# Routing table of an RWKV-6 + mixture-of-experts layer: one-hot matmuls replaced by scatters through DRAM

## The chip, the cores and the metric

The kernel runs on one core of a Trainium2 chip. The metric is device time in microseconds of one launch. Before the change it is 646.37 us, the median of three runs (645.12 to 648.51).

## The reference

One layer on `x` of shape (4, 1024, 256), float32: 4096 tokens of 256 channels. After a LayerNorm (`xn`) two branches read the same `xn`, and both are added to `x`.

```python
x = L0_attn_x
xn = _layernorm(x, axis=-1)
x = x + attn_ref(xn, ...) + ffn_ref(xn, ...)

# attn_ref: RWKV-6 time mixing, 4 heads of 64
x5 = x[None] + b_a[None] * miu            # b_a = previous token - token; miu: low-rank, 5 mixtures
w = td_miu + tanh(w_in @ tdA) @ tdB       # w_in .. g_in are the five mixtures x5[0] .. x5[4]
k = k_in @ Wk.T * exp(minimum(w, 0)); v = v_in @ Wv.T; r = r_in @ Wr.T
g = tanh(g_in @ Wg1) @ Wg2
y = wkv6(r, k, v, w, u)                   # S = S * exp(w_t) + k_t v_t, read with r_t (bonus u)
return groupnorm(y) * g @ Wo.T            # group norm with gamma and beta

# ffn_ref: top-1 mixture of 8 experts
probs = softmax(tokens @ Wr + br); expert = argmax(probs); max_prob = probs[expert]
out = (relu(tokens @ W1[expert] + b1[expert]) @ W2[expert] + b2[expert]) * max_prob
```

## The kernel before

Each of the five engines has its program written out by hand in its own function (`tensor_program`, `vector_program`, `scalar_program`, `gpsimd_program`, `sync_program`). An engine runs its instructions in that order and waits on semaphores; there is no planner. Below, VectorE is DVE in the profile, ScalarE ACT, GpSimd POOL and SyncE SP.

**Setup (0 to about 66 us).** Eight groups of 512 tokens are normalised, transposed, multiplied by the low-rank `A`, and give the expert logits. The normalised rows are kept in DRAM (`xn_d`), the low-rank codes too (`cd_d`). SP issues these DMAs one after the other behind the loads of inputs and weights.

**Attention.** The work is cut into 16 units: `u` is a pair of sequences (0, 1), `c` a chunk of 128 tokens (0 to 7). A unit goes through five mixtures (`mixed`, then `added`), decay, key, value, receptance and gate. Each mixture needs `ba`, the difference between a token and the one before it, made by POOL in `difference(u, c)`. Then a doubling scheme within the chunk follows: PE `level` or `block`, VectorE `level` (a masked copy) and `grow` (products in R, K and D at L938, L939 and L940). Last come the read-out and the update of the state, the group norm (`variance` on VectorE, `deviation` on POOL, `normed` and `affine` on VectorE), the gate (`gated`, L995) and the output. Units (0,0) and (1,0) run in a prologue; after that `half(h)` interleaves the end of one unit, the levels of the next, the start of a third, and up to three tiles of experts.

**Experts.** The 4096 tokens are sorted by expert into 39 tiles of 128 places (`FT` = 39). Each expert begins on a new tile, and places that no token takes are empty. `slots` gives each token its place: `slot` holds 128 * tile + row, for 128 partitions x 32 groups of tokens (`NT` = 32). The tiles need the inverse of this, `of_row[row, tile, :]`: the number of the token's row in `xn_d` (0 if the place is empty) and its probability. It is read by `rows_of_tiles`, in the first half, which makes `src_row` and `dst_row`; by the bias of a tile (`last_bias`, ACT); and by `expert_out`. A tile's tokens are then gathered from `xn_d` by an indirect DMA (`tokens`, L1429), and its results are added into `out` by another (`expert_rows`, L1443).

**How the inverse is made before.** VectorE compares each tile number with 0 to 38 (L840), giving `at_tile`, of 128 x 32 x 39. POOL multiplies that by the probabilities (L1491) and by the row numbers (L1493). VectorE compares each row in its tile with 0 to 127 (`at_rows`, L844, four times 8 groups). PE sums over the 128 partitions in 64 matmuls (`table`, L328; 32 groups, each of which the chip runs as two), 16 ahead of `level(0, 0, 6)` and 48 behind `receptance(1, 0)`. VectorE copies the sum out of PSUM (L848). `at_tile` and `at_row` lie in the memory of `w2`. So SP loads the experts' second weights (`W2`, 8 DMAs of 512 KB, L1592) only when the last of these matmuls is done.

**Order on the queues around the change.** POOL: `difference(1, 0)`, two products, `difference(0, 1)`, `deviation(0, 0)`, the zeros of `aT1` (L1497), `half(0)`, which has `difference(1, 1)` and the gathers of tiles 0 and 1. SP: loads of `W1`, `codes(0, 1)`, then, as soon as the experts of the tiles are known (semaphore `ex`), `bias(0)`, nine copies of `x` to `out`, `W2`, `half(0)`. VectorE in `half(0)`: ..., `levels(1, 0, 5)`, `rows_of_tiles`, `added(0, 1, 4)`, `gated(0, 0)`, `levels(1, 0, 6)`.

Of the kernel before, what the change touches and what calls it, by code (L numbers as in the profile page):

```python
# [6 lines left out]
F32 = mybir.dt.float32  # L7
F32R = mybir.dt.float32r
I32 = mybir.dt.int32
# [79 lines left out]
def program(nc, io):  # L89
    with ExitStack() as ctx:  # L90
        def sb(name, shape, dt=F32):
# [21 lines left out]
        placef = sb("placef", [P, 2, NT])  # L113

        src_row = sb("src_row", [P, FT], I32)
        dst_row = sb("dst_row", [P, FT], I32)
# [45 lines left out]
        xn_d = nc.dram_tensor("xn_d", [1 + TOK, C], F32, kind="Internal").ap()  # L162

        cd_d = nc.dram_tensor("cd_d", [2 * LORA, CODES], F32, kind="Internal").ap()

# [5 lines left out]

            "step exp cnt slot att ohp inv back srow drow ex "

# [34 lines left out]
        xxb = [D[:, u, :].rearrange("p (c n) -> p c n", c=CC) for u in range(2)]  # L208

        at_row = w2[:, 0:NT * P].rearrange("p (t n) -> p t n", n=P)  # L210
        at_tile = w2[:, NT * P:NT * (P + 2 * FT)].rearrange("p (t f) -> p t f", f=2 * FT)
        xtok = w2[:, 0:NT * C].rearrange("p (n c) -> p n c", n=NT)
# [69 lines left out]
        def tensor_program(pe):  # L282
# [34 lines left out]
            def counts():  # L317
# [3 lines left out]
                pe.matmul(L[1][:, NT * E:2 * NT * E], con[:, ONE:ONE + P], oh, start=True, stop=True).then_inc(s["cnt"])  # L321

            def table(g):

                pe.wait_ge(s["att"], 3)
                pe.wait_ge(s["ohp"], g + 1)
                for t in range(8 * g, 8 * g + 8):
                    i1 = pe.matmul(Y[:, 0:2 * FT], at_row[:, t, :], at_tile[:, t, :], start=(t == 0), stop=(t == NT - 1))  # L328
                if g == 3:
                    i1.then_inc(s["inv"])  # L330

# [146 lines left out]
            def read_out(u, c, b):  # L478
                q = seq(u, c)
                if b == 0:  # L480
                    if c == NCH - 1:
                        pe.wait_ge(s["gr"], NGROW * (q + 1))
                    pe.wait_ge(s["spread"], q + 1)
                    pe.wait_ge(s["v"], q + 1)
                    if q > 1:
                        pe.wait_ge(s["S_new"], q - 1)
                    if q:
                        pe.wait_ge(s["zc"], q)
                    else:
                        pe.wait_ge(s["z_pool"], 4)  # L490
                        pe.wait_ge(s["back"], 1)
# [169 lines left out]
            mixed(1, 0, 4)  # L661
            table(0)
            level(0, 0, 6)
            receptance(1, 0)
            for g in range(1, 4):
                table(g)
            block(0, 0)
# [35 lines left out]
        def vector_program(dve):  # L703
# [124 lines left out]
            def places_of_tiles():  # L828

                dve.wait_ge(s["slot"], 1)  # L830
                dve.tensor_scalar(place[:, 0, :], slot[:, :], 7, None, ALU.logical_shift_right).then_inc(s["slot"])
                dve.tensor_scalar(place[:, 1, :], slot[:, :], P - 1, None, ALU.bitwise_and).then_inc(s["slot"])
                dve.wait_ge(s["slot"], 3)
                dve.tensor_copy(placef[:, :, :], place[:, :, :]).then_inc(s["slot"])

                dve.wait_ge(s["slot"], 4)
                dve.wait_ge(s["xk"], 16 * (NJ + 1))
                dve.wait_ge(s["tr"], NJ)
                iota = rout[:, IOTA:IOTA + FT].rearrange("p (o f) -> p o f", o=1).broadcast_to([P, NT, FT])
                dve.tensor_tensor(at_tile[:, :, 0:FT], iota, bcast(placef[:, 0, :], FT), ALU.is_equal).then_inc(s["att"])  # L840

            def at_rows(g):
                iota = rout[:, IOTA:IOTA + P].rearrange("p (o n) -> p o n", o=1).broadcast_to([P, 8, P])
                dve.tensor_tensor(at_row[:, 8 * g:8 * g + 8, :], iota, bcast(placef[:, 1, 8 * g:8 * g + 8], P), ALU.is_equal).then_inc(s["ohp"])  # L844

            def table():
                dve.wait_ge(s["inv"], 1)
                dve.tensor_copy(of_row[:, :, :], Y[:, 0:2 * FT].rearrange("p (x f) -> p f x", x=2)).then_inc(s["back"])  # L848

            def rows_of_tiles():  # L850

                dve.wait_ge(s["back"], 1)
                dve.tensor_copy(src_row[:, :], of_row[:, :, 0]).then_inc(s["srow"])
# [235 lines left out]
            levels(0, 0, 2)  # L1089
            at_rows(0)  # L1090
            mixed(1, 0, 1)
            added(1, 0, 1)
            levels(0, 0, 3)
            at_rows(1)
            mixed(1, 0, 2)
            added(1, 0, 2)
            levels(0, 0, 4)
            at_rows(2)
            experts_of_tiles()
# [3 lines left out]
            levels(0, 0, 5)  # L1103
            at_rows(3)
            mixed(1, 0, 4)
            added(1, 0, 4)
            levels(0, 0, 6)
            grow(0, 0, 64, 6)
            table()
            for h in range(NU - 2):  # L1110
# [23 lines left out]
        def scalar_program(act):  # L1134
# [128 lines left out]
            def last_bias(f):  # L1263

                act.wait_ge(s[f"b2{f % 2}"], 16 * (f // 2 + 1))
                if f == 0:
                    act.wait_ge(s["back"], 1)
                act.activation(b2t[:, f % 2, :], b2t[:, f % 2, :], ACT.Copy, scale=of_row[:, f, 1:2]).then_inc(s["bp"])
# [133 lines left out]
        def gpsimd_program(pool):  # L1402
# [85 lines left out]

            pool.wait_ge(s["att"], 1)
            to = at_tile[:, :, 0:FT]  # L1490
# [23 lines left out]
        def sync_program(sp):  # L1514
# [67 lines left out]
            codes(0, 1)  # L1582
            sp.wait_ge(s["ex"], 1)
            bias(0)
# [4 lines left out]
            sp.dma_start(io["out"][TOK:TOK + P, :], io["x"][0:P, :]).then_inc(s["out"], 16)  # L1589
            sp.wait_ge(s["inv"], 1)  # L1590
            for e in range(E):
                sp.dma_start(w2[:, e * HC * C:(e + 1) * HC * C].rearrange("p (c n) -> p c n", c=HC),  # L1592
                             io["W2"][e].rearrange("(c p) n -> p c n", p=P)).then_inc(s["ew2"], 16)
            for h in range(NU - 2):
# [61 lines left out]
```

## Time and profile before

| | |
|---|---|
| median of 3 runs | 646.37 us |
| the profiled execution, its whole time | 645.12 us |
| its span, first to last instruction | 643.8 us |
| busy: PE / DVE / ACT / POOL | 573.7 / 440.9 / 280.6 / 193.5 us |
| instructions | 19310 |
| mean granted clock of TensorE | 0.954 of full speed |

The profile was taken on one execution. Times in it are counted from the first instruction. "Busy" leaves out waiting and the issuing of DMAs by SP; on POOL the making of a DMA's descriptors is shown as an instruction (DMA_INDIRECT, DMA_DIRECT2D), and the transfer itself runs on. A group of rows names the line, the engine, the operation, output and inputs by tile name, and the count. A number in brackets at the end of a row of a timeline is how long the engine was idle before, and what released it. 1.00 of the granted clock is 2.4 GHz, 0.50 is 1.2 GHz.

### The profile page before, as it was taken

The page shows a single profiled execution, that of the slowest core. Times are in us where ns is not written, and L with a number is a line of the kernel's source. Part 1 is how long each engine was busy: PE and PEld are TensorE (multiplying, and loading weights), DVE is VectorE, ACT ScalarE, POOL GpSimd, SP SyncE. Part 2 cuts the span into 40 slices and gives each one's busy share as a digit, 9 for nine tenths or more (in the row PEclk, how much of TensorE's full clock was granted, in tenths as well). Part 3 has the DMA queues.
Part 4 walks back from the last instruction along what each step waited for, and adds up shares of the span by engine and source line. Part 5 has one row for each costly group of instructions (what it writes and reads, how often), then busy time and mean ns, then how long its engine had stood idle before and what let it go on. Part 6 is the DMA issues. An engine that isn't in the chain of part 4 may idle for free.

```text
span 643.8 us, 19310 instructions
## 1 busy us (share of the span) xinstructions
PE 573.7 (89%) x7666; PEld 490.5 (76%) x7666; DVE 440.9 (68%) x1094; ACT 280.6 (44%) x596; POOL 193.5 (30%) x147
## 2 busy tenths in 40 slices
PE   2799365987899999999999999999999999999795
PEld 1789353975789898989888779898778888787583
DVE  5685578687867767676768685858585768685422
ACT  3576110133354545545453436353446363535341
POOL 4120011003134333342524232333323343323323
PEclk9889685998999999999999999999999999999988
DMA  9998790695133324243342415142414243221322
GB/s 283 221 286 224 196 259 1 227 315 107 25 68 60 75 49 85 44 85 50 62 73 45 79 25 92 35 86 43 83 26 92 42 87 48 32 37 32 61 35 33
DMA packets 60762, 61.31 MB, mean 95 GB/s; under 512 B 5137, under 2 KB 55058, under 8 KB 60530
## 3 DMA queue, kind: packets, MB, share of 16 engines
q1 hardware_dynamic: 47858, 45.27, 27.1%
q0 software_dynamic: 11840, 14.42, 14.9%
q8 instruction: 62, 1.02, 0.6%
q10 hardware_dynamic: 976, 0.38, 0.2%
q14 instruction: 26, 0.21, 0.1%
HBM read 41.32 MB, written 23.07 MB: 100 GB/s over the span
## 4 chain that ended last, share of the span: by engine, by line
PE 74%; DVE 11%; SPq 5%; issue 4%; DMA 3%; POOL 1%; ACT 0%; DVEq 0%; ACTq 0%; POOLq 0%
PE F L571 11%; PE F L563 10%; PE LL L451 7%; PE G L383 7%; PE YB L540 4%; PE G L352 4%; PE G L399 4%; PE YB L496 4%; PE YB L494 2%; PE YB L521 2%; PE YB L525 2%; SPq L1562 2%; PE G L414 2%; DVE mix L886 2%; PE YB L313 2%
## 5 line engine op out<-in xcount | busy, mean ns | idle before, releaser
L1443 POOL DMA_INDIRECT out<-ys,dst_row x39 | 65.5, 1679 | 205.5 <-DVE ys L1002 193.2
L886 DVE SCALAR_TENSOR_TENSOR mix<-G,vec,ba 128x256 f32<-128x256 f32 x160 | 69.6, 477 | 15.9 <-PE G L352 15.3
L922 DVE COPY_PREDICATED AP_<-msk,LL 128x256 f32<-128x256 uint32 x96 | 51.1, 532 | 41.3 <-PE LL L451 39.2
L563 PEld LDWEIGHTS F<-xsT,w1s 128*128 128x128 f32 x624 | 73.7, 192 | 7.3 <-issue 5.4
L571 PE MATMUL F<-w,hsT 128*128 x312 | 78.0, 394 | 0.8 <-ACT hsT L1294 0.8
L563 PE MATMUL F<-xsT,w1s 128*128 128x128 f32 x624 | 78.1, 278 | 0.7 <-ACT xsT L1276 0.7
L1294 ACT ACTIVATE hsT<-F,b1c 128x128 f32<-128x128 f32 x156 | 44.6, 368 | 67.4 <-PE F L563 67.4
L451 PEld LDWEIGHTS LL<-R,K 64*64 64x64 f32 x2560 | 46.6, 138 | 28.9 <-issue 20.9
L938 DVE TENSOR_TENSOR R<-R,D 128x256 f32<-128x256 f32 x112 | 50.1, 447 | 25.7 <-issue 19.0
L451 PE MATMUL LL<-R,K 64*64 64x32 f32 x2560 | 55.1, 225 | 13.3 <-DVE D L940 13.3
L571 PEld LDWEIGHTS F<-w,hsT 128*128 128x128 f32 x312 | 58.2, 193 | 10.1 <-issue 1.4
L894 DVE TENSOR_TENSOR mix<-mix,xnT 128x512 f32<-128x512 f32 x80 | 55.3, 691 | 2.2
L1429 POOL DMA_INDIRECT xs<-xn_d,src_row x39 | 44.3, 1135 | 32.1 <-PE F L552 18.3
L1276 ACT ACTIVATE xsT<-F 128x256 f32<-128x256 f32 x39 | 15.0, 383 | 80.8 <-PE F L552 80.8
L352 PE MATMUL G<-cd,bst 128*128 128x256 f32 x160 | 41.4, 348 | 9.5 <-issue 6.2
L1002 DVE SCALAR_TENSOR_TENSOR ys<-F,of_row,b2t 128x256 f32<-128x256 f32 x39 | 18.8, 483 | 44.1 <-PE F L571 43.1
L939 DVE TENSOR_TENSOR K<-K,D 128x256 f32<-128x256 f32 x112 | 48.8, 436 | 0.0
L1421 POOL TENSOR_TENSOR gn<-gn,small 128x8 f32<-128x8 f32 x16 | 26.8, 1674 | 62.8 <-DVE gn L975 60.4
L1287 ACT ACTIVATE w1s<-w 128x1024 f32 x39 | 41.6, 1067 | 3.2 <-issue 2.9
L352 PEld LDWEIGHTS G<-cd,bst 128*128 128x128 f32 x160 | 26.0, 197 | 14.0 <-issue 6.3
L1417 POOL TENSOR_TENSOR ba<-xnT 128x512 f32<-128x512 f32 x16 | 17.4, 1088 | 61.9 <-DVE mix L886 61.7
L383 PE MATMUL G<-mix,wk 128*128 128x256 f32 x128 | 33.1, 405 | 3.2 <-ACT D L1188 3.2
(151 smaller groups left out, 1096.0 us busy)
## 6 DMA issues: line engine op xcount, KB each, us to landing
cd<-cd_d SPq DMA_DIRECT2D x32, 320.0 KB, 6.1
w<-in_W SPq DMA_DIRECT2D x16, 512.0 KB, 8.7
cd_d<-cd SPq DMA_DIRECT2D x32, 160.0 KB, 3.4
b2t<-in_b SPq DMA_DIRECT2D x39, 128.0 KB
w<-in_x SPq DMA_DIRECT2D x8, 512.0 KB, 9.7
xn_d<-w SPq DMA_DIRECT2D x8, 512.0 KB
out<-in_x SPq DMA_DIRECT2D x8, 512.0 KB, 8.9
out<-res POOLq DMA_DIRECT2D x16, 256.0 KB, 4.4
```

The source lines that it names most:

```text
L352: i1 = pe.matmul(bk[:, cc * UN:(cc + 1) * UN], bst[:, n, cc * P:(cc + 1) * P], cd[:, u, n, :].bitcast(F32R), start=True, stop=True)
L383: i1 = pe.matmul(bank(u, c, name)[:, co * UN:(co + 1) * UN], w[:, cc, co * P:(co + 1) * P], mixed_in(u, c, n, cc), start=(cc == 0), stop=( ...
L451: i1 = pe.matmul(pairs[at, (h * CC + cc) * UB + b, 0:LEAF // 2], K[rows, u, cc, b, at], now, start=True, stop=True, tile_position=(HEAD * ...
L563: i1 = pe.matmul(FB[:, k * P:(k + 1) * P], w1s[:, cc, k, :], xsT[:, cc, :], start=(cc == 0), stop=(cc == 1))
L571: i1 = pe.matmul(FB[:, 0:C], hsT[:, k, :], w2[:, bass.ds(number[f] * (HC * C) + k * C, C)], start=(k == 0), stop=(k == HC - 1))
L886: i1 = dve.scalar_tensor_tensor(mixed_in(u, c, n, cc), bk[:, cc * UN:(cc + 1) * UN], cvec(LAM + CC * n, cc), ba[:, cc, :, :].rearrange("p ...
L894: dve.tensor_tensor(buf, buf, xunit(u, c, 1), ALU.add).then_inc(s["x"])
L922: dve.copy_predicated(to, m, now.rearrange("p g (n t) -> p g n t", t=B)).then_inc(s["a"])
L938: dve.tensor_tensor(r2, r2, bcast(tt[:, :, 0], B), ALU.mult)
L939: dve.tensor_tensor(k2, k2, bcast(tt[:, :, 1], B), ALU.mult)
L1294: i1 = act.activation(hsT[:, k, :], FB[:, k * P:(k + 1) * P], ACT.Relu, bias=b1c[:, bass.ds(number[f] * HC + k, 1)])
L1443: pool.indirect_dma_start(io["out"], bass.IndirectOffsetOnAxis(dst_row[:, f:f + 1], 0), ys[:, f % 2, :], None, compute_op=ALU.add).then_in ...
```

## The change

The inverse is made by writing into DRAM. A table `tile_d` of 4992 entries of 8 bytes, one for each place, is zeroed by one DMA of SP in the setup. VectorE copies each token's row number and probability side by side (`kept_of`) and makes `entry` = row * 39 + tile. POOL then issues 32 indirect DMAs, one for each group of 128 tokens, that write the 8 bytes of each token to its entry; the difference for (0, 1) stands behind the 19th and the deviation of (0, 0) behind the 29th. When all have landed POOL reads the table back into `of_row`. The 64 matmuls, the five comparisons, the two products and the copy out of PSUM are gone, and `w2` is free earlier: SP issues the loads of `W2` behind `codes(0, 1)`, ahead of the wait for `ex`.

```diff
+        entry = sb("entry", [P, NT], I32)
+        kept_of = sb("kept_of", [P, NT, 2])
+        tile_d = nc.dram_tensor("tile_d", [P * FT, 2], F32, kind="Internal").ap()
...
-            def table(g):
-                pe.wait_ge(s["att"], 3)
-                pe.wait_ge(s["ohp"], g + 1)
-                for t in range(8 * g, 8 * g + 8):
-                    i1 = pe.matmul(Y[:, 0:2 * FT], at_row[:, t, :], at_tile[:, t, :], start=(t == 0), stop=(t == NT - 1))
...
             mixed(1, 0, 4)
-            table(0)
             level(0, 0, 6)
             receptance(1, 0)
-            for g in range(1, 4):
-                table(g)
             block(0, 0)
...
             def places_of_tiles():
+                dve.tensor_copy(kept_of[:, :, 0], rout[:, ROW:ROW + NT])
+                dve.tensor_copy(kept_of[:, :, 1], prob[:, :]).then_inc(s["ent"])
                 dve.wait_ge(s["slot"], 1)
...
                 dve.wait_ge(s["slot"], 4)
-                dve.wait_ge(s["xk"], 16 * (NJ + 1))
-                dve.wait_ge(s["tr"], NJ)
-                dve.tensor_tensor(at_tile[:, :, 0:FT], iota, bcast(placef[:, 0, :], FT), ALU.is_equal).then_inc(s["att"])
-            def at_rows(g):
-                dve.tensor_tensor(at_row[:, 8 * g:8 * g + 8, :], iota, bcast(placef[:, 1, 8 * g:8 * g + 8], P), ALU.is_equal).then_inc(s["ohp"])
-            def table():
-                dve.wait_ge(s["inv"], 1)
-                dve.tensor_copy(of_row[:, :, :], Y[:, 0:2 * FT].rearrange("p (x f) -> p f x", x=2)).then_inc(s["back"])
+                dve.scalar_tensor_tensor(entry[:, :], placef[:, 1, :], float(FT), placef[:, 0, :], ALU.mult, ALU.add).then_inc(s["ent"])
             def rows_of_tiles():
-                dve.wait_ge(s["back"], 1)
+                dve.wait_ge(s["back"], 16)
...
             difference(1, 0)
-            pool.wait_ge(s["att"], 1)
-            pool.tensor_tensor(at_tile[:, :, FT:2 * FT], to, bcast(prob[:, :], FT), ALU.mult).then_inc(s["att"])
-            pool.wait_ge(s["att"], 2)
-            pool.tensor_tensor(to, to, bcast(rout[:, ROW:ROW + NT], FT), ALU.mult).then_inc(s["att"])
-            difference(0, 1)
-            deviation(0, 0)
+            pool.wait_ge(s["ent"], 2)
+            pool.wait_ge(s["tz"], 16)
+            for t in range(NT):
+                pool.indirect_dma_start(tile_d, bass.IndirectOffsetOnAxis(entry[:, t:t + 1], 0), kept_of[:, t, :], None).then_inc(s["kept"], 16)
+                if t == 18:
+                    difference(0, 1)
+                elif t == 28:
+                    deviation(0, 0)
+            pool.wait_ge(s["kept"], 16 * NT)
+            pool.dma_start(of_row[:, :, :], tile_d.rearrange("(p f) o -> p f o", f=FT)).then_inc(s["back"], 16)
             pool.wait_ge(s["ex"], 1)
             pool.memset(aT1, 0.0).then_inc(s["z_pool"])
...
             sp.dma_start(xn_d[0:1, :], hsT[0:1, 0:CC, :]).then_inc(s["xk"], 16)
+            sp.dma_start(tile_d.rearrange("(p f) o -> p (f o)", f=FT), hsT[:, 0:1, 0:2 * FT]).then_inc(s["tz"], 16)
...
             codes(0, 1)
+            sp.wait_ge(s["xk"], 16 * (NJ + 1))
+            sp.wait_ge(s["tr"], NJ)
+            for e in range(E):
+                sp.dma_start(w2[:, e * HC * C:(e + 1) * HC * C]..., io["W2"][e]...).then_inc(s["ew2"], 16)
             sp.wait_ge(s["ex"], 1)
             bias(0)
...
-            sp.wait_ge(s["inv"], 1)
-            for e in range(E):
-                sp.dma_start(w2[:, e * HC * C:(e + 1) * HC * C]..., io["W2"][e]...).then_inc(s["ew2"], 16)
```

`bias` of tile 0 (ACT) waits for the read-back in the same way, and `read_out(0, 0, 0)` (PE) no longer waits for `back`.

## Rows read from the trace of the kernel before

**Rows 1.** The page's first part: busy us, share of the span, instructions.

```profile
PE 573.7 (89%) x7666; PEld 490.5 (76%) x7666; DVE 440.9 (68%) x1094; ACT 280.6 (44%) x596; POOL 193.5 (30%) x147
```

**Rows 2.** The chain that ended last, pieces in order: start us, us, what.

```profile
28.20 0.34 SPq L1564
...
118.73 1.74 PE YB L328 x16
...
123.00 5.32 PE YB L328 x48
...
179.70 1.92 PE F L571 x8
```

**Rows 3.** Timeline of DVE, 84 to 165: start us, us, what, idle before.

```profile
92.87 0.20 DVE L834 CAST placef<-place 128x64 f32<-128x64 int32 x1
93.10 1.46 DVE L840 TENSOR_TENSOR w<-AT,placef 128x1248 f32<-128x1248 f32 x1
...
97.52 2.52 DVE L939 TENSOR_TENSOR K<-K,D 128x256 f32<-128x256 f32 x1
...
129.04 0.42 DVE L938 TENSOR_TENSOR R<-R,D 128x256 f32<-128x256 f32 x1 [5.81 <-PE LL L464]
...
130.82 0.88 DVE L886 SCALAR_TENSOR_TENSOR mix<-G,vec,ba 128x256 f32<-128x256 f32 x2 [0.79 <-PE G L352]
...
145.69 0.17 DVE L975 TENSOR_SCALAR gn<-gn 128x8 f32<-128x8 f32 x1
...
153.25 0.18 DVE L853 CAST src_row<-of_row 128x39 int32<-128x39 f32 x1
...
153.69 0.68 DVE L894 TENSOR_TENSOR mix<-mix,xnT 128x512 f32<-128x512 f32 x1
155.48 0.69 DVE L995 TENSOR_TENSOR z<-yn,YB 128x512 f32<-128x512 f32 x1 [1.11 <-PE YB L525]
```

**Rows 4.** Busy time by stretch: us, engines' busy us (instructions), PEclk, DMA share, GB/s.

```profile
101.00:112.00 11.00, 5.07 (x110) 4.21 (x106) 8.74 (x18) 0.63 (x2) 0.00 (x0) 0.50 0.01 1
```

**Rows 5.** Timeline of POOL, 60 to 200.

```profile
94.64 2.68 POOL L1491 TENSOR_TENSOR w<-w,prob 128x1248 f32<-128x1248 f32 x1 [3.97 <-DVE w L840]
...
120.99 1.55 POOL L1417 TENSOR_TENSOR ba<-xnT 128x512 f32<-128x512 f32 x1 [21.23 <-DVE mix L886]
145.94 1.64 POOL L1421 TENSOR_TENSOR gn<-gn,small 128x8 f32<-128x8 f32 x1 [23.41 <-DVE gn L975]
...
153.73 1.73 POOL L1429 DMA_INDIRECT xs<-xn_d,src_row  x1 [3.53 <-DVE src_row L853]
155.76 0.99 POOL L1429 DMA_INDIRECT xs<-xn_d,src_row  x1 [0.30 <-issue]
```

**Rows 6.** Groups over the span: count, busy us, mean ns, idle before.

```profile
L1443 POOL DMA_INDIRECT out<-ys,dst_row x39 | 65.5, 1679 | 205.5 <-DVE ys L1002 193.2 <-DMA out<-res 7.6 <-issue 4.7
...
L939 DVE TENSOR_TENSOR K<-K,D 128x256 f32<-128x256 f32 x112 | 48.8, 436 | 0.0
...
L1429 POOL DMA_INDIRECT xs<-xn_d,src_row x39 | 44.3, 1135 | 32.1 <-PE F L552 18.3 <-issue 10.3 <-DVE src_row L853 3.5
...
L844 DVE TENSOR_TENSOR w<-AT,placef 128x1024 f32<-128x1024 f32 x4 | 4.9, 1221 | 0.0
```

**Rows 7.** Timeline of PE, 84 to 165.

```profile
153.67 1.74 PE L525 MATMUL YB<-wg,tg 32*32 32x256 f32 x16
```

**Rows 8.** L1429: durations in ns, then its landings; last, the landings of L1443.

```profile
L1429 POOL DMA_INDIRECT xs<-xn_d,src_row x39: 986/1038/1729, 153.7 to 605.3; - x39
...
DMA to landing us min/median/max: 2.8/4.0/7.3
...
DMA to landing us min/median/max: 3.7/5.0/6.8
```

**Rows 9.** DMA issues: what, queue, count, KB each, median us to landing.

```profile
out<-res POOLq DMA_DIRECT2D x16, 256.0 KB, 4.4
```

**Rows 10.** Timeline of SP's queue.

```profile
116.80 0.38 SPq L1537 DMA_DIRECT2D b2t<-in_b  x1
...
128.34 10.85 SPq L1592 DMA_DIRECT2D w<-in_W  x8
```

More of the change, by code:

```diff
@@ L170, in program @@
             "ls bst wvc ew1 ew2 "
-            "step exp cnt slot att ohp inv back srow drow ex "
+            "step exp cnt slot ent tz kept back srow drow ex "
             "cr0 cr1 "
@@ L208, in program @@
         xxb = [D[:, u, :].rearrange("p (c n) -> p c n", c=CC) for u in range(2)]
-        at_row = w2[:, 0:NT * P].rearrange("p (t n) -> p t n", n=P)
-        at_tile = w2[:, NT * P:NT * (P + 2 * FT)].rearrange("p (t f) -> p t f", f=2 * FT)
         xtok = w2[:, 0:NT * C].rearrange("p (n c) -> p n c", n=NT)
@@ L321, in counts @@
                 pe.matmul(L[1][:, NT * E:2 * NT * E], con[:, ONE:ONE + P], oh, start=True, stop=True).then_inc(s["cnt"])
-            def table(g):
-                pe.wait_ge(s["att"], 3)
-                pe.wait_ge(s["ohp"], g + 1)
-                for t in range(8 * g, 8 * g + 8):
-                    i1 = pe.matmul(Y[:, 0:2 * FT], at_row[:, t, :], at_tile[:, t, :], start=(t == 0), stop=(t == NT - 1))
-                if g == 3:
-                    i1.then_inc(s["inv"])
             def mixed(u, c, n):
@@ L490, in read_out @@
                         pe.wait_ge(s["z_pool"], 4)
-                        pe.wait_ge(s["back"], 1)
                 for cc in range(CC):
@@ L1089, in vector_program @@
             levels(0, 0, 2)
-            at_rows(0)
             mixed(1, 0, 1)
@@ L1093, in vector_program @@
             levels(0, 0, 3)
-            at_rows(1)
             mixed(1, 0, 2)
@@ L1097, in vector_program @@
             levels(0, 0, 4)
-            at_rows(2)
             experts_of_tiles()
@@ L1103, in vector_program @@
             levels(0, 0, 5)
-            at_rows(3)
             mixed(1, 0, 4)
@@ L1108, in vector_program @@
             grow(0, 0, 64, 6)
-            table()
             for h in range(NU - 2):
@@ L1266, in last_bias @@
                 if f == 0:
-                    act.wait_ge(s["back"], 1)
+                    act.wait_ge(s["back"], 16)
                 act.activation(b2t[:, f % 2, :], b2t[:, f % 2, :], ACT.Copy, scale=of_row[:, f, 1:2]).then_inc(s["bp"])
@@ L1487, in gpsimd_program @@
             difference(1, 0)
-            pool.wait_ge(s["att"], 1)
-            to = at_tile[:, :, 0:FT]
-            pool.tensor_tensor(at_tile[:, :, FT:2 * FT], to, bcast(prob[:, :], FT), ALU.mult).then_inc(s["att"])
-            pool.wait_ge(s["att"], 2)
-            pool.tensor_tensor(to, to, bcast(rout[:, ROW:ROW + NT], FT), ALU.mult).then_inc(s["att"])
-            difference(0, 1)
-            deviation(0, 0)
+            pool.wait_ge(s["ent"], 2)
[8 more added lines that the diff above has]
+            pool.dma_start(of_row[:, :, :], tile_d.rearrange("(p f) o -> p f o", f=FT)).then_inc(s["back"], 16)
             pool.wait_ge(s["ex"], 1)
@@ L1582, in sync_program @@
             codes(0, 1)
+            sp.wait_ge(s["xk"], 16 * (NJ + 1))
+            sp.wait_ge(s["tr"], NJ)
+            for e in range(E):
+                sp.dma_start(w2[:, e * HC * C:(e + 1) * HC * C].rearrange("p (c n) -> p c n", c=HC),
+                             io["W2"][e].rearrange("(c p) n -> p c n", p=P)).then_inc(s["ew2"], 16)
             sp.wait_ge(s["ex"], 1)
@@ L1589, in sync_program @@
             sp.dma_start(io["out"][TOK:TOK + P, :], io["x"][0:P, :]).then_inc(s["out"], 16)
-            sp.wait_ge(s["inv"], 1)
-            for e in range(E):
-                sp.dma_start(w2[:, e * HC * C:(e + 1) * HC * C].rearrange("p (c n) -> p c n", c=HC),
-                             io["W2"][e].rearrange("(c p) n -> p c n", p=P)).then_inc(s["ew2"], 16)
             for h in range(NU - 2):
```

2 lines of the change are left out of this document (removed).

## The prediction

> **What bounds the kernel now.** The engine table comes first [rows 1]: PE is busy for 573.7 of 643.8 us, POOL for 193.5. From about 160 us on PE hardly stops, and the change touches nothing there; so what counts is the stretch before it, from 93 us, where the expert routing ends, to 154 us, where its result is first read. The chain of waits is read next [rows 2]: it runs through the last 48 matmuls of the table, `table(1)` to `table(3)`, 5.32 us without a gap. VectorE confirms it [rows 3]: its next product at 129.04 waited 5.81 us. VectorE is the other bound of the stretch: it works 8.74 of the 11 us from 101 to 112 [rows 4]. POOL is nearly idle here [rows 5]: the first of two products at 94.64, a difference at 120.99 that waited 21.23 us, the deviation at 145.94, then its first token gathers.
>
> **What goes.** VectorE loses the comparison L840 (1.46 us) and four of L844 (4.9 us) [rows 3, 6]. It loses the slowdown by POOL's products too: K's product at 97.52 took 2.52 us [rows 3] against a mean of 0.44 [rows 6], 2.1 us more. It gains two copies and one small operation; placef's cast takes 0.20 [rows 3], so 0.5 us together. PE loses 64 matmuls, 7.1 us: 1.74 for the first sixteen and 5.32 for the others [rows 2]. VectorE is thus some 8 us shorter before mixture 0 of unit (0,1), which now starts at 130.82 [rows 3]; with PE's 7.1 us gone as well I put the moment at which both engines would be ready for it at 119 to 121.
>
> **What comes, on POOL.** 32 indirect DMAs in a row, 128 indices each, with the difference behind the 19th and the deviation behind the 29th. The trace has no plain scatter. The nearest rows are the 39 token gathers, 128 indices each too: mean 1135 ns, from 986 to 1729 [rows 6, 8]; two of them in a row stand 0.30 us apart [rows 5]. The 39 scatters of expert rows take 1679 ns on average, but they add into `out`, and the adding needs the old row beside the new one, work that neither a gather nor a plain scatter has. So one of the new ones costs between 1.29 us (0.99 + 0.30) and 1.98 (1.68 + 0.30); I take the gathers' mean, 1.14 + 0.30 = 1.44, since number of indices and bytes without adding are nearest to them. The 8 bytes per index instead of 1 KB don't enter, as the span on POOL is the making of the list and not the transfer.
>
> The steps: the slots' cast ends near 93.1 [rows 3], with the 0.5 us added POOL starts at 93.6.
> - 19 scatters, 27.4 us: 121.0. The difference needs the last mixture of (1,0), before the change done at 120.99 and now earlier, so it doesn't wait. With 1.4 and a gap of 0.3 it ends at 122.7.
> - Mixture 0 of (0,1) reads it. It starts at 122.7 and not at 130.82: 8.1 us earlier, 2 to 3 us after everything else is ready.
> - 10 scatters, 14.4 us: 137.1. The variance ends 15.04 us behind mixture 0 (145.86 less 130.82 [rows 3]), at 137.7. So the deviation starts at once, and its 1.65 us [rows 5] end at 139.4, as soon after the variance as before.
> - 3 scatters, 4.3 us: 143.7. The last one's issue starts at 142.6. From issue to landing a gather takes 4.0 (2.8 to 7.3) [rows 8]: 146.6. The DMAs landed long before don't matter.
> - The table is read back, 128 rows of 312 bytes. Nearest are the gathers, at least 2.8, and the attention rows from POOL, 4.4 [rows 8, 9]; I take 3.5: 150.1.
> - On VectorE `rows_of_tiles` is queued ahead of the fifth sum of (0,1) and of the gated product (L995), and both wait with it. Before, it started at 153.25 and L995 waited 1.11 us for the gate matmuls that end at 155.41 [rows 3, 7]. So lateness up to 154.3 costs nothing. All 8.1 us of the earlier start would bring `rows_of_tiles` to 145.1; it waits 5 us there, PE runs out of work behind the gate matmuls, and 154.3 less 150.1 leaves 4.2 us.
>
> Behind that nothing gives the 4.2 back: the first gathers start just behind the row numbers, as before, and PE asks for the first tile only in the next half.
>
> **The other edits.** The zeroing of the DRAM table is one more DMA on SP between L1564 and the first kept rows. That part of SP's queue is in the chain that ended last [rows 2], one issue there costs 0.34 us and the next stands right behind it. I charge 0.4 us in full (bounds 0 and 0.5). W2's eight loads go ahead of the bias and of the eight copies x to out: they move from 128.34 to about 88. On SP bias 0 and these copies stand behind them; in the trace the loads take 10.85 us to issue [rows 10], so SP is through at about 99, while the expert numbers let bias 0 go at 116.80 [rows 10], less some 8. Nothing is late by it. The earlier arrival gains nothing either: the first matmul on W2 is at 179.70 [rows 2]. The code loads for unit (1,1), which stood behind W2, start earlier; nothing in the chain waited for them. What the load does beside the scatters is only to make their landings slower; the last three land at a time when both big streams are over. `read_out` loses its wait for the copy of the table, which was never the last. The zeros of aT1 move behind the read-back's issue, to about 148; the first to need them is ACT's block (1,0), which comes behind L995 at 155.48 [rows 3], so 7 us of cover are left.
>
> The clock: from 101 to 112 the granted clock is 0.50, the 1.2 GHz level, with PE busy for 5.07 of 11 us [rows 4]. Both levels could last a bit longer or shorter; I put 0 on it, within 1 us to either side.
>
> Sum against the profiled execution: 645.12 - 4.2 + 0.4 = 641.3. This execution was the fastest of the three shown; their median is 646.37, 1.25 more. Set on the median, the forecast is 642.6.
>
> **Rivals.** Everything hangs on the pitch of the scatters: 0.1 us more costs 2.2 us at the end while the variance comes later than the 29th scatter (19 and 3 of them count), and 3.2 us beyond.
>
> (a) The difference and the read-back come sooner. With the shortest gather throughout (1.29) the difference ends at 119.8, mixture 0 is bound by VectorE and PE at 120, the variance ends at 135, the last scatter starts at 139.6, lands 2.8 later and is read back in 3: 145.4. Gain 154.3 - 145.4 = 8.9, less 0.4: 637.9 on the median. For it: many gathers took 0.99. Against: the stretch is one in which VectorE seldom rests [rows 4].
>
> (b) VectorE holds POOL back. The gather at 153.73 ran beside the sum of 128x512 at 153.69 and took 1.73 us; the next, beside L995, 0.99 [rows 3, 5]. If half of the scatters meet such an operation, the pitch is 1.29 + 0.37 = 1.66, a third of them 1.54. At 1.6: difference at 125.7, ten scatters to 141.7, deviation to 143.4, last issue 146.9, landed 150.9, read back 154.4. The gain is gone: 154.4 against 154.3, and with 0.4 for SP 646.9. For it: from 93 to 120 VectorE is rarely idle, and POOL's products and K's product did collide. Against: the mean over all 39 gathers, most of which ran beside VectorE's work too, is 1.135.
> The Trainium skill (SBUF — State Buffer, the box on "DVE blocks DMA" and "Who interferes with whom") says that descriptors of POOL's DMAs can't be written while VectorE holds the port pair that both share, which two-port copies do. It adds that an operation of VectorE with two SBUF inputs holds only the reading side. By the rule in its hard form every such sum would block a scatter for its whole length, which is (b); the gather of 1.73 us agrees with that, and the 0.99 of the next too.
>
> (c) Slower: a scatter costs what the adding one costs, 1.98 us. Then the difference ends at 132.9 and mixture 0 is 2.1 us later than before the change; ten scatters end at 152.7 with the variance long done, the deviation at 154.4, the last issue at 158.6, landed with that row's 5.0 [rows 8] at 163.6 and read back at 167.1. VectorE waits in `rows_of_tiles` with PE behind it, 12.8 us beyond 154.3: 659.6 on the median. The point from which it is slower is a pitch of about 1.6. Against it: the adding explains 1.68 against 1.14.
>
> **How the numbers follow.** Forecast 0.44, (a) 0.16, (b) 0.28, (c) 0.12. Within 0.5% (3.2 us), which is about what a measurement of this kernel can tell from none, lies between 643.1 and 649.6. The forecast has its own range from 640 to 645 (pitch 1.33 to 1.52): 0.32 of its 0.44 count as faster, the rest as same. (a) is faster; of (b) 0.17 are same and 0.09 slower, 0.02 faster; (c) is slower. Faster 0.50, same 0.29, slower 0.21. The range for 8 in 10: from 637.9, which is (a), to 653, which leaves out (c) and no more; the likeliest case's own is 640 to 645.
>
> **What would show it.** In the changed kernel: 32 scatters on POOL of about 1.1 us each with 0.3 between; the difference near 121 and mixture 0 on VectorE released by it near 122.7; the deviation without delay behind the variance; a wait of VectorE of some 5 us ahead of the cast to src_row, released by a DMA, near 150; PE's gap behind the gate matmuls; no L328, L840 or L844, and K's product near 97 at 0.42 us. If scatters average above 1.3 us, the forecast is wrong toward (b) or (c); if VectorE doesn't wait at src_row, toward (a).

## The result, and the profile after

The changed kernel takes 668.32 us (median, 666.41 to 670.31) against 646.88 for the kernel before on the same chip: a ratio of 1.034 [1.030, 1.038], 21.4 us slower. The forecast of 642.6 was wrong in size and in sign. The profiled execution took 671.27, its span is 670.0 against 643.8.

The chain of waits is read first (start, length, what held the end back):

```profile
97.08 6.82 another core or an unknown queue
...
106.28 14.77 another core or an unknown queue
...
137.52 8.39 issue
...
170.52 3.66 DMA tile_d<-kept_of,entry
174.47 2.07 DMA of_row<-tile_d
176.57 0.52 DVE src_row L832
```

Where the chain of before ran through `table` [rows 2], three stretches of 6.8, 14.8 and 8.4 us now have no instruction in them, and for two of them the profile knows no releaser. There is one core, so "another core" only says that the signal that ended the wait isn't explained. POOL's timeline says what it did meanwhile (start, us, what, idle before and releaser):

```profile
93.54 1.37 POOL L1466 DMA_INDIRECT tile_d<-kept_of,entry  x1 [2.97 <-DVE entry L827]
95.21 1.21 POOL L1466 DMA_INDIRECT tile_d<-kept_of,entry  x1 [0.30 <-issue]
96.72 0.96 POOL L1466 DMA_INDIRECT tile_d<-kept_of,entry  x1 [0.30 <-issue]
...
116.97 0.96 POOL L1466 DMA_INDIRECT tile_d<-kept_of,entry  x1 [0.30 <-issue]
132.69 1.54 POOL L1391 TENSOR_TENSOR ba<-xnT 128x512 f32<-128x512 f32 x1 [14.76 <-DVE mix L865]
134.39 0.99 POOL L1466 DMA_INDIRECT tile_d<-kept_of,entry  x1 [0.16 <-issue]
...
145.92 0.96 POOL L1466 DMA_INDIRECT tile_d<-kept_of,entry  x1 [0.30 <-issue]
166.05 1.67 POOL L1395 TENSOR_TENSOR gn<-gn,small 128x8 f32<-128x8 f32 x1 [19.18 <-DVE gn L954]
...
170.52 1.32 POOL L1466 DMA_INDIRECT tile_d<-kept_of,entry  x1 [0.30 <-issue]
174.47 0.59 POOL L1472 DMA_DIRECT2D of_row<-tile_d  x1 [2.63 <-DMA tile_d<-kept_of,entry]
```

The scatters start at 93.54, where they were expected, and are cheaper than expected: 0.96 us and 0.30 between, a pitch of 1.27 instead of 1.44. The first 19 are done at 117.9. But the difference does not follow: POOL waits 14.76 us for a mixture of VectorE, and 19.18 for the variance. POOL isn't late, the others are. Their timelines show why. PE (the last column as above):

```profile
97.84 1.08 PE L444 MATMUL LL<-R,K 64*64 64x32 f32 x32
98.85 1.12 PE L356 MATMUL G<-mix,tdA 128*64 128x128 f32 x8
106.26 0.80 PE L345 MATMUL G<-cd,bst 128*128 128x256 f32 x2 [6.29 <-issue]
106.99 1.06 PE L444 MATMUL LL<-R,K 64*64 64x32 f32 x27
108.87 0.32 PE L444 MATMUL LL<-R,K 64*64 64x32 f32 x2 [0.82 <-issue]
110.31 0.28 PE L444 MATMUL LL<-R,K 64*64 64x32 f32 x1 [1.13 <-issue]
111.01 0.30 PE L444 MATMUL LL<-R,K 64*64 64x32 f32 x1 [0.41 <-issue]
112.41 0.21 PE L444 MATMUL LL<-R,K 64*64 64x32 f32 x1 [1.10 <-issue]
123.23 1.13 PE L369 MATMUL G<-tw,tdB 64*64 64x128 f32 x16 [10.61 <-DVE mix L865]
...
136.65 0.43 PE L411 MATMUL G<-mix,wg 128*32 128x64 f32 x16
137.01 0.51 PE L345 MATMUL G<-cd,bst 128*128 128x256 f32 x2
145.91 0.80 PE L345 MATMUL G<-cd,bst 128*128 128x256 f32 x2 [8.39 <-issue]
```

VectorE and ScalarE:

```profile
95.48 0.41 DVE L918 TENSOR_TENSOR K<-K,D 128x256 f32<-128x256 f32 x1
...
103.92 0.72 DVE L901 COPY_PREDICATED AP_<-msk,LL 128x256 f32<-128x256 uint32 x1 [6.19 <-remote]
...
121.07 0.43 DVE L901 COPY_PREDICATED AP_<-msk,LL 128x256 f32<-128x256 uint32 x1 [14.14 <-remote]
...
146.14 0.88 DVE L865 SCALAR_TENSOR_TENSOR mix<-G,vec,ba 128x256 f32<-128x256 f32 x2 [8.54 <-issue]
```

```profile
110.30 0.28 ACT L1154 ACTIVATE tw<-G 128x128 f32<-128x128 f32 x1 [13.23 <-remote]
...
145.42 0.44 ACT L1185 ACTIVATE tg<-G 128x320 f32<-128x320 f32 x1 [6.92 <-remote]
```

Read them in pairs. The matmuls of L444 end at 98.9; VectorE's masked copy needs only those and starts at 103.92. The matmuls of L356 end at 99.97; ScalarE's `tw` needs only them and starts at 110.30. The next L444 group needs nothing further once it has begun, yet its last five matmuls come out in four pieces until 112.6, and the copy behind it starts at 121.07, 8.5 us later. The third stall takes a detour: the mixture matmul at 145.91 waits for ScalarE's `tg`, which waits for PE's own L411, done at 137.1. Each time PE's work is done and its signal comes 5 to 10 us late, or PE itself proceeds from one matmul to the next late. The trace also records when each semaphore is updated, and it confirms the reading: the updates of these four groups (L444, L356, L444, L411) are recorded 4.97, 10.30, 8.43 and 8.32 us behind the end of their last matmul, and none of VectorE or ScalarE in this stretch more than 0.01 us late. "remote" is what the profile writes where a signal arrives long after the work it reports. Almost nobody computes in the meantime (busy us and instructions of PE, PEld, DVE, ACT, POOL, then the granted clock, DMA share and GB/s):

```profile
101.00:112.00 11.00, 2.69 (x33) 2.25 (x34) 2.98 (x7) 0.28 (x1) 8.26 (x10) 0.50 0.55 169
112.00:118.00 6.00, 0.21 (x1) 0.00 (x0) 0.00 (x0) 0.00 (x0) 4.71 (x5) 0.50 0.02 1
...
150.00:156.00 6.00, 6.00 (x41) 5.88 (x37) 2.13 (x4) 0.00 (x0) 0.00 (x0) 0.50 0.01 3
```

In the 11 us for which [rows 4] showed VectorE busy for 8.74, it now works 2.98. The last row is the second price: after such a pause PE is granted 0.50, the 1.2 GHz level, and works through six full microseconds of its path at it.

### The profile page after: what moved, and what is told of

It is laid out like the page before. It is cut to its first block, busy times and chain, and to the rows that moved or that the text cites. A ratio compares the mean times of both kernels' runs of the same rounds, so it can differ in the third digit from the quotient of the medians.

```text
span 670.0 us, 19207 instructions
## 1 busy us (share of the span) xinstructions
PE 575.6 (86%) x7602; PEld 490.5 (73%) x7602; DVE 433.1 (65%) x1091; ACT 280.8 (42%) x596; POOL 221.2 (33%) x178
## 4 chain that ended last, share of the span: by engine, by line
PE 70%; DVE 10%; issue 6%; SPq 5%; DMA 3%; another core or an unknown queue 3%; POOL 2%; ACT 1%; DVEq 0%; ACTq 0%; POOLq 0%
PE F L563 11%; PE F L555 10%; PE G L376 7%; PE LL L444 6%; PE YB L532 4%; PE YB L488 4%; PE G L345 4%; PE G L392 3%; PE YB L486 3%; PE G L407 2%; SPq L1539 2%; PE YB L513 2%; PE YB L517 2%; DVE mix L865 2%
## 5 line engine op out<-in xcount | busy, mean ns | idle before, releaser
L444 PEld LDWEIGHTS LL<-R,K 64*64 64x64 f32 x2560 | 47.9, 139 | 31.1 <-issue 20.0
L444 PE MATMUL LL<-R,K 64*64 64x32 f32 x2560 | 56.6, 226 | 15.9 <-DVE D L919 12.3
L917 DVE TENSOR_TENSOR R<-R,D 128x256 f32<-128x256 f32 x112 | 48.4, 432 | 25.0 <-issue 19.9
L918 DVE TENSOR_TENSOR K<-K,D 128x256 f32<-128x256 f32 x112 | 46.6, 416 | 0.0
L488 PE MATMUL YB<-V,AT 128*128 128x64 f32 x256 | 37.2, 270 | 0.0
L1466 POOL DMA_INDIRECT tile_d<-kept_of,entry x32 | 32.0, 999 | 12.2 <-issue 9.2
```

What stands on the lines that cost most here:

```text
L444: i1 = pe.matmul(pairs[at, (h * CC + cc) * UB + b, 0:LEAF // 2], K[rows, u, cc, b, at], now, start=True, stop=True, tile_position=(HEAD * ...
L917: dve.tensor_tensor(r2, r2, bcast(tt[:, :, 0], B), ALU.mult)
L918: dve.tensor_tensor(k2, k2, bcast(tt[:, :, 1], B), ALU.mult)
```

## The experiments

Those of parts 1 to 3 are small edits to the changed kernel; the kernels of part 4 are built from the kernel before. The ratio is to the kernel before on the same chip, whose medians were 645.5 to 648.0.

**1. Without the scatters.** The 32 calls and the wait for them go.

```diff
-                pool.indirect_dma_start(tile_d, bass.IndirectOffsetOnAxis(entry[:, t:t + 1], 0), kept_of[:, t, :], None).then_inc(s["kept"], 16)
-            pool.wait_ge(s["kept"], 16 * NT)
```

> Leaves out the 32 scatters and the wait for them; the table stays at the zeros of its first DMA, so every tile gathers the zero row. All theories: the stalls of PE at 99 to 121 and 137 to 146 are gone and VectorE's wait ahead of src_row too; with some 8 to 11 us less work before the read-out the time is 635 to 640. If it stays above 655, the scatters are not the cause at all.

635.56 us, ratio 0.9855 [0.984, 0.987]. Rows of its POOL and VectorE, and its windows:

```profile
113.57 1.46 POOL L1391 TENSOR_TENSOR ba<-xnT 128x512 f32<-128x512 f32 x1 [23.04 <-DVE mix L865]
134.05 1.64 POOL L1395 TENSOR_TENSOR gn<-gn,small 128x8 f32<-128x8 f32 x1 [19.03 <-DVE gn L954]
```

```profile
141.47 0.18 DVE L832 CAST src_row<-of_row 128x39 int32<-128x39 f32 x1
```

```profile
101.00:112.00 11.00, 8.49 (x119) 7.20 (x112) 7.48 (x20) 0.84 (x2) 0.00 (x0) 0.69 0.60 178
112.00:118.00 6.00, 5.17 (x80) 3.86 (x79) 4.52 (x13) 3.17 (x7) 1.46 (x1) 1.00 1.08 383
```

Everything else in the change is worth 9.9 us. (Without the scatters every tile gathers the zero row, but that doesn't distort the comparison: from `src_row` to the end it is 492.8 us here and 493.4 in the changed kernel.) Against this trace the loss of the changed kernel splits up: the difference is 19.1 us later (132.69 against 113.57), which is the first two stalls; the deviation is 32.0 later (166.05 against 134.05), so 12.9 more from the third and from PE's low clock behind it; `src_row` 35.1 later (176.57 against 141.47), 3.1 more from the last three scatters and their landing. The spans differ by 35.7.

**2. What about the scatters does it?** Six kernels change one property each of the 32 DMAs, or what runs beside them. Gathers of 8 bytes in their place (a read of the table into a spare tile), writes of 512 bytes an index into another tensor, 64 indices each instead of 128, and W2 loaded as late as before:

```diff
-indirect_dma_start(tile_d, bass.IndirectOffsetOnAxis(entry[:, t:t + 1], 0), kept_of[:, t, :], None)...
+indirect_dma_start(took[:, t, :], None, tile_d, bass.IndirectOffsetOnAxis(entry[:, t:t + 1], 0))...                   # gather8
+indirect_dma_start(wide_d, bass.IndirectOffsetOnAxis(entry[:, t:t + 1], 0), con[:, 0:P], None)...                       # wide512
+indirect_dma_start(tile_d, bass.IndirectOffsetOnAxis(entry[0:64, t:t + 1], 0), kept_of[0:64, t, :], None)...           # rows64
```

> The 32 scatters become 32 gathers of 8 bytes from the same table into a spare tile, same indices, same places on POOL; the result isn't used. Theory A (small writes into DRAM hold up PE's signals): PE's two long stalls vanish, time near 640 to 645. Theory C (the number of DMAs from POOL in a row, whatever they move): the same stalls, 660 to 670. Theory B (the early load of W2 beside them): stalls in 98 to 106 only, 650 to 655.

> The 32 scatters write 512 bytes per index into another DRAM tensor instead of 8 into the table; the table stays zero. Theory A: writes of 512 bytes aren't partial ones, so the stalls vanish: 640 to 648. Theory C: the same stalls as with 8 bytes, 660 to 670.

> The 32 scatters carry only the indices of partitions 0 to 63, 64 descriptors each; the other half of the entries stays zero. If PE's delay goes with the share of the time in which POOL makes lists or with the number of descriptors per us, it shrinks to little: pitch about 0.8 to 1.0, time 636 to 645. If each indirect DMA costs PE the same, however short, PE loses as much as with 128, 660 to 670.

> The change with W2's eight loads put back behind the copies of x to out. Theory B (W2 beside the scatters): the stalls at 99 to 121 vanish and the time falls to 650 or less. Theories A and C: the stalls stay, 663 to 670, since from 106 on no big stream runs beside the second half of the first stall.

All four are slow in the same way: 670.48, ratio 1.039 [1.037, 1.041]; 666.18, 1.032 [1.028, 1.036]; 670.58, 1.038 [1.031, 1.046]; 667.48, 1.034 [1.030, 1.038]. PE waits 12.03 us for a mixture in the first and 16.11, 11.95, 16.27 us in the others, where the changed kernel has 10.61. So it isn't the writing into DRAM, the small pieces, the number of indices or the W2 stream beside them. (The scatters of 64 indices were expected every 0.8 to 1.0 us; they came every 1.20, so they were as dense as before with half the indices.) In the kernel with W2 late the DMA engines have nothing else to do while it happens:

```profile
101.00:112.00 11.00, 2.42 (x34) 1.90 (x34) 1.02 (x2) 0.28 (x1) 8.42 (x9) 0.50 0.02 1
```

Then the same number of plain DMAs of 128 x 8 bytes, from POOL and from SP (the table is then not the inverse):

```diff
-                pool.indirect_dma_start(tile_d, bass.IndirectOffsetOnAxis(entry[:, t:t + 1], 0), kept_of[:, t, :], None).then_inc(s["kept"], 16)
+                pool.dma_start(tile_d[P * t:P * (t + 1), :], kept_of[:, t, :]).then_inc(s["kept"], 16)     # direct32; sp32: sp., ahead of W2
```

> Each of the 32 indirect DMAs becomes a plain DMA from POOL of the same 128 x 8 bytes, to consecutive entries, so the table is in the wrong order. If the indirection is what holds up PE's signals, PE's stalls between 99 and 146 vanish and the time is 638 to 645. If any row of DMAs from POOL does it (lists of 128 descriptors written one after the other), they stay, 655 to 670; a plain one may be made faster (0.6 us for the read-back), so the stalls would be shorter in proportion.

> No scatter on POOL; SP issues 32 plain DMAs of 128 x 8 bytes in a row, from 93 to about 106, ahead of W2, with the same semaphore; table in the wrong order. If the small packets or the completions' increments on the way to the semaphores hold up PE, it stalls here too, 645 to 655. If it takes POOL's making of the lists, PE runs on, and the time is that without scatters, 635 to 638.

640.54, ratio 0.990 [0.981, 0.999], and 637.00, 0.984 [0.976, 0.992]. The first, on POOL and on ScalarE:

```profile
93.26 10.34 POOL L1466 DMA_DIRECT2D tile_d<-kept_of  x19 [2.98 <-DVE entry L827]
```

```profile
99.72 0.28 ACT L1154 ACTIVATE tw<-G 128x128 f32<-128x128 f32 x1 [2.96 <-PE G L356]
```

Nineteen plain DMAs at 0.55 us, more than twice as dense as the scatters, and `tw` starts at 99.72 instead of 110.30. (One gap of 2.72 us before a matmul at 135.49 is left, behind its second series.) The small packets and the signals of completion are the same, so they aren't it either. Nor is it the number in flight: the plain DMAs take 7.8 us to landing (median), so some 14 are in flight at a time (an estimate, 7.8 / 0.55), while the recorded landings of the scatters take 3.1 us, two or three at a time. No signal of PE is over 0.05 us late from 93 to 150 in the kernel with plain DMAs. What is left is what only the indirect form has.

**3. Number or pace?** Only the first 8 scatters:

```diff
+                if t < 8:
                     pool.indirect_dma_start(...)
```

> Only the first 8 scatters are made; 24 are left out, their entries stay zero. If PE's delay builds up with the number in a row, the first update (5 us late with all of them, at 103.9) is late here too and PE recovers 2 to 3 us behind the 8th scatter, near 106: it loses 5 to 8 us in all, time 641 to 646. If PE were held until all scatters of the program are through, it would be the same as in the change up to 121.

639.69, ratio 0.990 [0.987, 0.993]: 8 scatters already cost 2.8 us over none by the ratios and 4.1 by the medians, with one wait of 6.08 us at PE, which is over at 105. It loses a little less than the 5 to 8 us expected. Then all 32, slower. `paced` waits for each landing before the next scatter; `gap1` and `gap2` put one or two fills of 128x256 between them:

```diff
+                if t:
+                    pool.wait_ge(s["kept"], 16 * t)                                       # paced
                 pool.indirect_dma_start(...)
+                for g in range(k):                                                        # gap1: k = 1, gap2: k = 2
+                    if t or g:
+                        pool.wait_ge(s["pad"], k * t + g)
+                    pool.memset(ys[:, 0, 0:256], 0.0).then_inc(s["pad"])
```

> Before each scatter POOL waits until the one before has landed, so only one is in flight and POOL has gaps. If a backlog of DMAs in flight holds up PE, PE's updates arrive on time throughout (within 0.1 us of the end of the matmuls), although the whole is late since POOL needs about 3 us for each scatter: 32 x 3 = 96 us, read-back near 195, time 680 to 700. If every scatter costs PE a fixed time, whatever the pace, the updates of PE are late again.

> Behind each scatter POOL clears 128x256 of a tile not yet in use (about 0.3 us), so that a scatter is issued every 1.6 to 1.7 us and not every 1.27, and POOL's making of lists takes some 58% of the time. With 1.27 PE's updates are up to 10 us late, with 2.4 (one in flight) they are on time. If the delay grows with the load above some pitch, PE loses clearly less than before (stalls of 0 to 5 us in place of 23); then the read-back decides, 93.6 + 32 x 1.65 + 6 = 152, time 640 to 648. If the lack of any wait on a landing is what matters, and not the pitch, the stalls stay: 665 to 675.

> The same with two clearings, a scatter every 2.0 to 2.1 us. By the theory of the pitch PE's updates are on time; the read-back comes at 93.6 + 32 x 2.05 + 6 = 165, 20 us after it is wanted, so the time is 652 to 660, all of it VectorE's waits for POOL. By the other, stalls as in the change and later still: above 680.

| | pitch, us | us | ratio to before | longest wait of PE at 98 to 125 | latest signal of PE, us late, 93 to 150 | `tw` on ScalarE |
|---|---|---|---|---|---|---|
| changed kernel | 1.27 | 668.32 | 1.034 [1.030, 1.038] | 10.61 | 10.30 | 110.30 |
| gap1 | 1.46 | 657.75 | 1.018 [1.012, 1.025] | 5.53 | 5.54 | 104.45 |
| gap2 | 1.82 | 656.09 | 1.016 [1.011, 1.021] | 2.60 | 1.42 | 99.96 |
| paced | 2.4 and more | 693.93 | one run | 2.23 | 0.92 | 100.38 |
| without scatters | none | 635.56 | 0.9855 [0.984, 0.987] | 2.23 | 1.06 (beside a gather) | 98.46 |

The stalls shrink with the pace; at 1.82 PE's longest wait is near that of the kernel without scatters. Both pitches came out shorter than expected (1.6 to 1.7 and 2.0 to 2.1). `gap1`, expected at 640 to 648, still had stalls and missed; `gap2` fell within 652 to 660. The time hardly falls from 1.46 to 1.82, since now the queue is too long. In the kernel with two fills PE waits for a mixture that waits for POOL's difference, which stands behind the 19th scatter:

```profile
128.97 1.04 POOL L1391 TENSOR_TENSOR ba<-xnT 128x512 f32<-128x512 f32 x1
```

```profile
131.76 1.12 PE L356 MATMUL G<-mix,tdA 128*64 128x128 f32 x8 [7.78 <-DVE mix L873]
```

The difference has no idle time before it: here POOL is the bound, as rival (c) of the prediction had it. At the paces tried, 32 scatters are dense enough to hold up PE, or slow enough to be late, or both.

**4. Fewer scatters, spaced.** This predicts a kernel that is faster than the one before and the changed one: part of the 32 groups by scatter at 1.8 us, the rest by the old one-hot table, and the difference where VectorE is ready for it. `hyb16` scatters 16 groups and `hyb24` 24; VectorE adds the two halves of `of_row`. The core of the edit, shortened (words in brackets stand for code):

```diff
+            for t in range(H):                                  # H = 16 or 24
+                pool.indirect_dma_start(tile_d, ..., kept_of[:, t, :], None).then_inc(s["kept"], 16)
+                if t == 0: (product with prob, groups H to 31)
+                elif t == 1: (product with the row numbers)
+                elif t not in (11, ...): two fills of 128x256
+                if t == 11: difference(0, 1)
...
+                dve.tensor_tensor(of_row[:, :, :], of_row[:, :, :], of_more[:, :, :], ALU.add).then_inc(s["both"])
```

> Groups 0 to 15 of the tokens go by scatter, with two fills of 128x256 (or one of the products) behind each, at a pitch of about 1.8 us; groups 16 to 31 go by the old one-hot table (32 matmuls as the chip runs them, one comparison with half the groups, two with 128 rows), and VectorE adds the two halves when the first of them is read. W2 is loaded late, as before the change. Nothing is left out. Theory 'pace': TensorE's signals are on time at 1.8 us; VectorE is about 4.2 us and TensorE 3.5 us shorter than before the change, the last scatter lands near 127, the read-back long before it is needed, the adding costs 0.3: about half of the 9.9 us, 640 to 643. Rival 'number': any series costs TensorE in proportion to its scatters (32 cost 33 us over the kernel without them, 16 cost 16): 652 to 658. Rival 'the table halves cost more than half' (an indirect DMA between the products, split waits): 645 to 647, no change.

> The same with groups 0 to 23 by scatter and 24 to 31 by the table (16 matmuls as the chip runs them, a comparison with a quarter of the groups, one with 128 rows); the difference stands behind the 12th scatter and the deviation behind the 22nd. Nothing is left out. Theory 'pace': no stalls of TensorE; the last scatter lands near 143 and is read back near 145, when it is needed at about 144: 638 to 642. Rival 'number': 24 scatters cost 24 us of the kernel without them, less what the table costs: 655 to 664. Rival 'pool': the 24 are not through in time because the deviation and the difference take their place in the queue, 643 to 648.

`hyb16` takes 642.49, ratio 0.994 [0.991, 0.996], 12 runs; `hyb24` 645.72, 0.999 [0.997, 1.002]. In neither is a signal of PE more than 1.4 us late from 93 to 150, so pace decides and not number. `hyb16` gains 4.1 us by its ratio. `hyb24` gains nothing, for a reason that none of the three theories had:

```profile
143.01 0.96 POOL L1499 DMA_INDIRECT tile_d<-kept_of,entry  x1 [0.16 <-issue]
150.20 0.59 POOL L1518 DMA_DIRECT2D of_more<-tile_d  x1 [6.23 <-DMA tile_d<-kept_of,entry]
```

```profile
136.00:143.00 7.00, 4.95 (x80) 3.64 (x78) 5.95 (x17) 3.48 (x6) 3.96 (x5) 1.00 1.14 297
143.00:150.00 7.00, 5.82 (x84) 3.67 (x84) 3.45 (x10) 0.00 (x0) 0.96 (x1) 0.56 0.85 151
```

POOL is through at 144.0, and the last scatter lands 6.2 us later, while the DMA engines are full of W2 (share 1.14 and 0.85). W2 must wait for the table's matmuls, as before the change, and so falls on the landing. `hyb24b` and `hyb16b` load W2 behind the read-back, with the codes of (1,1) ahead of it:

```diff
+            codes(1, 1)
             sp.wait_ge(s["inv"], 1)
+            sp.wait_ge(s["back"], 16)
             for e in range(E):
                 sp.dma_start(w2[...], io["W2"][e]...)
```

> As the kernel with 24 scatters and 8 groups by the table, but SP loads W2 behind the read-back, with the codes of (1,1) ahead of it. Nothing is left out. Theory 'landing': from 131 on the DMA engines are free, the last scatter lands within 2 us of its descriptors (145 to 146 instead of 149.9) and VectorE has the table at about 148 instead of 152.35: 4 to 4.5 us less than 645.7, so 640 to 642. Rival 'queue': the landing is slow for another reason, such as the scatters' own backlog, and the time stays within 1.5 us of 645.7.

> As the kernel with 16 scatters and 16 groups by the table, with W2 moved in the same way. Nothing is left out. Its read-back was 15 us ahead of its need, so the landing gains nothing: within 1.5 us of 642.5, if loading W2 some 12 us later costs nothing itself. Rival: TensorE waits for W2 at its first matmul near 172, or the loads collide with the first gathers of tokens: 644 to 648.

`hyb24b` takes 640.43, ratio 0.990 [0.987, 0.993]: 1.0% faster than the kernel before and 4% faster than the changed one. `hyb16b` takes 643.37, 0.992 [0.990, 0.994], the same as without the move, since its read-back had time to spare. In `hyb24b` the landing takes 1.42 us behind the descriptors and VectorE has the table at 147.5 instead of 152.35:

```profile
142.94 1.14 POOL L1499 DMA_INDIRECT tile_d<-kept_of,entry  x1 [0.16 <-issue]
145.51 0.59 POOL L1518 DMA_DIRECT2D of_more<-tile_d  x1 [1.42 <-DMA tile_d<-kept_of,entry]
```

```profile
136.00:143.00 7.00, 5.00 (x81) 3.72 (x79) 6.23 (x17) 3.48 (x6) 4.12 (x6) 1.00 0.02 4
```

The Trainium skill (DMA: Bandwidth & Descriptors, Queues, rings and completion order) says that each DMA engine takes turns between the queue rows that have work for it, and changes over only after a whole packet. The two windows and the two landings, 6.2 and 1.4 us, agree with it; the turns themselves are not shown.

## Why the prediction was wrong, point by point

- **VectorE is the other bound, the table is on the path, removing both makes room: right.** Without scatters mixture 0 of (0,1) is ready at 118.35, against 119 to 121 in the prediction, and the removed work is worth 9.9 us at the end, near rival (a)'s 8.9. K's product took 0.41 us at 95.48, as the prediction had it, against 2.52 in [rows 3].
- **Start of the scatters, 93.6: right** (93.54). **Pitch 1.44: too long.** It was 1.27, below even the 1.29 of rival (a), although the same POOL descriptors, for 1 KB an index, average 1.14 + 0.30 in [rows 5, 6]. Taken with the rest of the sum, that alone would have given rival (a), 637.9.
- **The failed step: that both engines are ready for mixture 0 at 119 to 121 while the scatters run.** It charged the scatters to POOL alone and let PE and VectorE run on beside them. With them running, PE's signals came up to 10 us late, and mixture 0 of (0,1) started at 146.14 instead of 122.7 (before: 130.82, [rows 3]). The runs put 32 dense scatters at about 31 us (ratios 1.034 and 0.9855 of some 646), where the prediction charged them 2 to 3 us at mixture 0 and 3.9 more at the read-back. Spacing them to 1.82 us, with fills of POOL between them and nothing else changed, removed the long stalls; plain DMAs in their place did too.
- **Rival (b)** had an interference, but in the wrong place: VectorE against POOL. 26 of the 32 scatters took 0.96 us, and VectorE stood most of the time; with VectorE at work, in the kernel with two fills, most took 0.96 too. It gave 646.9. **Rival (c)** had the right sign (659.6, outside the range as well) by another mechanism, POOL's queue as the bound. That mechanism did appear, in the kernel with two fills, but not in the changed one, where POOL waited 14.76 and 19.18 us. None of the three had the engine with nothing to do with POOL as the victim.
- **Three scatters, landing, read-back.** From the end of the deviation to `src_row` the prediction had 139.4 to 150.1, 10.7 us; it was 167.7 to 176.6, 8.9. The landing behind the last descriptors took 2.6 and the read-back 2.1 from its start, not 3.5.
- **W2 earlier: no gain, no harm, right.** With W2 late the kernel takes 667.48 against 668.32. That a stream of this size on top of a landing costs 4.8 us was mentioned ("make their landings slower") and judged harmless, which it was there; in `hyb24` it took the whole gain.
- **SP's zeroing, 0.4 us:** not told apart; the slots' work starts no later in the profile after.
- **The clock, put at 0 within 1 us: not isolated, and probably too small.** Behind the third pause PE ran from 145 to 156 at a granted 0.50. From mixture 0 of (0,1) to the deviation the changed kernel took 19.9 us (146.14 to 166.05) and the one without scatters 15.7 (118.35 to 134.05). The 4.2 between them are shared by the low clock and by two signals of PE that were 2.2 and 1.4 us late.

The Trainium skill (SBUF — State Buffer, Who interferes with whom) says: "PE and ACT never wait on anyone." By it, which speaks of SBUF's ports, PE would have run as in the kernel without scatters, and the sum would have been close to rival (a)'s. The trace doesn't contradict it as a rule on ports, but PE's last five matmuls of L444, at 108.87 to 112.41, had no wait between them in the program and came in four pieces: PE can be held up in another way.

## What stays open

How an indirect DMA reaches PE. The runs exclude direction, size, number of indices, total number, the W2 stream and the completion signals of plain DMAs; VectorE's and ScalarE's own signals came on time in the same stretch (within 0.01 us). Whether PE's fetching of its instructions, its queue of signals or something on their way is slowed wasn't measured. In the dense stretches the trace also lacks records: of the 512 completions of the 32 scatters 117 are there in the changed kernel, 379 at a pitch of 1.82 and all 512 in `paced`. That shows that something is overloaded along with PE, not what. Pitch and the share of its time that POOL spends on the lists (0.96 of 1.27 us, 0.96 of 1.82) were changed together and are not told apart. Nor was it tried whether a series at 1.6 us is free, or other shapes of indirect DMA.

## What to carry to other kernels

A dense series of indirect DMAs can cost far more than the time of the queue it stands in, here about 31 us: price it by a run of the real pattern beside the engines that should hide it, and space them by other work of POOL (1.8 us apart made no long stall here, 1.27 did). The kernel before already held a sign of it, though not in its rows: in its main loop (160 to 620 us), where indirect DMAs come one or two at a time, 30 of the 153 signals that PE gave while POOL made such a DMA, or within 1 us behind it, are recorded 0.3 to 1.34 us late, and none of 280 others is over 0.04 us late. A cost per instruction taken from isolated instances says nothing of 32 in a row. And a transfer whose landing ends a chain should have no large stream issued just ahead of it: moving 4 MB behind it was worth 5 to 6 us.

## What the runs showed of the hardware

- 32 indirect DMAs at 1.27 us from POOL delay TensorE's signals by up to 10.3 us and stretch its matmuls; at 1.46 by up to 5.5, at 1.82 or slower by 1.4 at most. 8 of them cost 3 to 4 us. Indirect DMAs that come one or two at a time delay them by up to 1.34 us. VectorE's and ScalarE's signals are never over 0.01 us late in these stretches.
- A scatter of 128 indices costs POOL 0.96 us plus 0.30 between two, one of 64 indices 0.90: most of it doesn't go with the number of indices. A gather costs the same (0.95), and 512 bytes an index no more than 8 (0.96). A plain DMA of 128 x 8 bytes costs 0.55 without a gap.
- With the DMA engines idle a scatter lands 1.4 us behind its descriptors; behind W2's loads it took 6.2.
